# Expert stages of 127 and 47 tiles, and a woven order of VectorE's instructions in two other stages

## The chip, the cores and the metric

The kernel runs on one core of a Trainium2 chip, one launch for the whole computation. The metric is the device time in microseconds of one execution. A core has TensorE (matrix products into PSUM), VectorE and ScalarE (elementwise work), GpSimd, and DMA queues issued by SyncE and GpSimd. Each engine runs its own instructions in order; between engines, and where an instruction reads what the instruction just ahead of it on the same engine wrote, semaphores order them.

## What is computed

Two layers on x of shape (2, 2048, 256) in float32, 4096 tokens in all, each with a mixer and a mixture of experts, everything with a residual sum:

```python
x = x + L0_attn(layernorm(x))   # gated loop with a complex decay, group norm, FFN
x = x + L0_ffn(layernorm(x))    # 64 experts, top 2, width 512
x = x + L1_attn(layernorm(x))   # Mamba: 512 channels, 16 states, scan over time
x = x + L1_ffn(layernorm(x))    # 16 experts, top 1, width 512, and a shared expert

# in L0_attn: |a| and phase of a = x @ Wa, then a running product over time
a_c = sigmoid(abs(a_c)) * exp(1j * angle(a_c))
h_t = a_c_t * h_(t-1) + k_t * v_t;   y = q * h
# in L1_attn, for each channel d and state n
h = exp(dt * A) * h + (dt * x) * B;   y = sum_n h * C
```

## The kernel before

`build` runs stage after stage, each in a block with a barrier at its end: `gate_loop` (0 to 336 us), `gate_ffn_route` (to about 720), `expert_tiles` for layer 0 (to about 1430), `state_space` (to about 2595), `route`, and `expert_tiles` for layer 1. What stands here concerns three of them.

**Expert tiles.** `Routing` (455) gives each expert's tokens whole tiles of 128 rows: at most (T k + E 127) // 128 tiles, rounded up to a multiple of 4 in line 463, so 128 for 64 experts with 2 choices and 48 for 16 with 1. `expert_tiles` (1247) does the same for every tile: SyncE loads the 1.5 MB of weights of its expert (1303), GpSimd gathers 128 rows (1312), TensorE transposes them (1335), makes gate and up products (1345) and the down product of the tile before (1354), ScalarE and VectorE work on those, GpSimd scatters (1318). Tiles run in turns of 8: `steps` (1285) unrolls the first turn, loops over those between and unrolls the last. Four weight buffers, two of most others.

**Gate loop.** `gate_loop` (117) goes through 8 blocks of 512 time steps; every array of 256 channels is two halves c = 0, 1 of 128 channels by 512 steps. VectorE (main loop at the end of the function, 434 to 449) runs for block i, in this order: `half_tangent(i)` (372; sum, reciprocal, product), `states(i-1)` (395; products, four scans, products), `phase(i)` (383; sign, scan, rounding, subtraction), `kv_products(i+1)` (364), `squared_length(i+1)` (369), `outputs(i-1)` (416). In `half_tangent`, `phase` and `outputs` half 0 goes through all its operations, each waiting for the one ahead of it (`ch.link`, which marks and waits), before half 1 starts. ScalarE runs for block i: `decay` (290), `angle` (296; needs the tangent, `t_done`), `squares(i+1)` (252), `copy_k` (266), `sum_squares(i-1)` (313), `rotation(i)` (302 to 305; needs `turn_done`, the last operation of `phase` for that half, starts with half 0), `copy_q(i+1)` (272), `magnitude(i+1)` (280 to 284; the square root `mag_done` that `half_tangent(i+1)` waits for). Where it changes function it loads a table.

**State space.** `state_space` (1410) goes through 8 blocks of 512 time steps, four a batch entry, and in a block through 16 steps, one for each state n. The 512 channels are four chunks c of 128. A step, spread over the engines:

- TensorE: `spread(b, n)` (1633) brings row n of B into all partitions of the one PSUM buffer `bB`, once VectorE has done all products of the step before (`dbu_done`).
- VectorE: `half_step(b, n, half)` (1933), twice a step: one product `DBU = DTX * bB` of two chunks (1939), then two scans into `H` (1946), each group after a wait for the one ahead. `DBU` in PSUM has room for two chunks. Scans start from `c_h`, the state carried from the block before, but in blocks 0 and 4 from zero.
- ScalarE: `decays` (1800), one or two steps ahead.
- GpSimd: copies the last column of `H` to `c_h` (1551, if the next block needs it) and multiplies `H` by C (1556).
- TensorE: `add_up(b, n - 2)` (1643) sums that into `y`, 8 matmuls. `H` has 5 buffers.

Other work is written into fixed steps of this loop. TensorE prepares the next block: `turn` in step 0, `x_part` (1574) before and `convolve` (1599) after the `add_up` in steps 1, 2, 4, 5, `x_proj` in 7, `dt_proj` in 8 and 9; `z_part` in 11 and 12; `out_part` of the block before in 3 and 6. In its queue `spread(b, n + 1)` is the first instruction of iteration n. GpSimd does the next block's `low_part` (1524 to 1526) after its products 9 and 10, `step_size` (1532, 1534) after 11 and 12, and in step 2 `gate` (1540). VectorE has `add_skip` (1925) in step 2, `add_out` (1931) in 4 and 7, `split_bc` (1917 to 1920) in 8, each between the two halves. Block 0 has no block behind it, block 7 none to prepare.

Semaphores count: `dbu_done` and `scanned` go up by one a half step, so two a step.

## Time and profile before

| | us |
|---|---|
| median of 3 runs | 3134.0 |
| lowest, highest | 3131.38, 3134.49 |
| profiled execution | 3140.11 |
| its span, first to last instruction | 3138.4 |
| TensorE, VectorE, GpSimd, ScalarE busy | 2620.0, 1914.1, 1356.5, 1109.0 |
| mean granted TensorE clock | 0.914 of full speed |

The profile is of one execution, so sums are made against its own span. A row of a time line gives start, duration, engine, line, operation, result and operands, sizes, how many in a row, and in brackets for how long the engine stood idle before it and what ended that; equal instructions in a row are merged. [...] Names: `gl_` gate loop, `ss_` state space, `experts_` both expert stages.

### The profile page before, as it was taken

The page shows a single profiled execution, that of the slowest core. Times are in us where ns is not written, and L with a number is a line of the kernel's source. Part 1 is how long each engine was busy: PE and PEld are TensorE (multiplying, and loading weights), DVE is VectorE, ACT ScalarE, POOL GpSimd, SP SyncE. Part 2 cuts the span into 40 slices and gives each one's busy share as a digit, 9 for nine tenths or more (in the row PEclk, how much of TensorE's full clock was granted, in tenths as well). Part 3 has the DMA queues.
Part 4 walks back from the last instruction along what each step waited for, and adds up shares of the span by engine and source line. Part 5 has one row for each costly group of instructions (what it writes and reads, how often), then busy time and mean ns, then how long its engine had stood idle before and what let it go on. Part 6 is the DMA issues. An engine that isn't in the chain of part 4 may idle for free. (4 is left out here: it accounts for less than half of the span.)

```text
span 3138.4 us, 35727 instructions
## 1 busy us (share of the span) xinstructions
PE 2620.0 (83%) x12234; PEld 1788.8 (57%) x12234; DVE 1914.1 (61%) x3442; ACT 1109.0 (35%) x1793; POOL 1356.5 (43%) x855
## 2 busy tenths in 40 slices
PE   6773499956999999996688888888988687997998
PEld 3331377746999999994234333333433234666997
DVE  6999778851122112225998999989999994331111
ACT  6776122211111111112564654645555331221111
POOL 0000135543333333330377969778696850113332
PEclk9887699978999999997789899998989898998999
DMA  3000101007998999885001000010110101117996
GB/s 116 0 0 0 47 21 35 28 21 256 327 324 327 324 323 328 311 310 193 27 28 40 27 34 34 27 34 28 34 34 27 39 23 34 41 41 264 349 348 233
DMA packets 95734, 395.26 MB, mean 126 GB/s; under 512 B 21910, under 2 KB 49062, under 8 KB 73088
## 3 DMA queue, kind: packets, MB, share of 16 engines
q1 hardware_dynamic: 74016, 351.47, 31.8%
q0 software_dynamic: 21600, 42.37, 3.7%
q8 instruction: 55, 0.90, 0.1%
q14 instruction: 63, 0.52, 0.1%
HBM read 364.94 MB, written 39.29 MB: 129 GB/s over the span
## 5 line engine op out<-in xcount | busy, mean ns | idle before, releaser
L1556 POOL TENSOR_TENSOR ss_h<-ss_h,ss_cs 128x2048 f32<-128x2048 f32 x127 | 574.4, 4525 | 75.7 <-DVE ss_h L1946 67.6
L1643 PE MATMUL ss_y<-ss_h,all_ident 128*128 128x512 f32 x1016 | 516.2, 656 | 56.1 <-POOL ss_h L1556 56.1
L1401 DVE TENSOR_TENSOR experts_in<-experts_sil,experts_pU 128x512 f32<-128x512 f32 x176 | 120.9, 687 | 648.2 <-PE experts_pU L1345 624.6
L1946 DVE TENSOR_TENSOR_SCAN ss_h<-ss_da,ss_c_h,ss_dbu 128x512 f32<-128x512 f32 x384 | 470.8, 1268 | 7.1 <-ACT ss_da L1800 0.3
L1643 PEld LDWEIGHTS ss_y<-ss_h,all_ident 128*128 128x128 f32 x1016 | 211.4, 212 | 328.6 <-issue 258.0
L1800 ACT ACTIVATE ss_da<-ss_dt,ss_decay 128x512 f32<-128x512 f32 x512 | 326.7, 711 | 106.3 <-DVE ss_h L1946 65.5
L1939 DVE TENSOR_TENSOR ss_dbu<-ss_dtx,ss_bB 128x1024 f32<-128x1024 f32 x256 | 314.7, 1229 | 64.0 <-PE ss_bB L1633 37.5
L1345 PE MATMUL experts_pG<-experts_xt,experts_wa 128*128 128x128 f32 x2816 | 346.5, 277 | 1.7 <-DMA experts_wa<-in_w_all 1.6
L1345 PE MATMUL experts_pU<-experts_xt,experts_wa 128*128 128x128 f32 x2816 | 343.2, 275 | 0.0
L1345 PEld LDWEIGHTS experts_pG<-experts_xt,experts_wa 128*128 128x128 f32 x2816 | 331.5, 193 | 2.9 <-ACT experts_xt L1371 1.8
L1354 PE MATMUL experts_pY<-experts_wa,experts_in 128*128 128x256 f32 x1408 | 332.7, 379 | 0.0
L1345 PEld LDWEIGHTS experts_pU<-experts_xt,experts_wa 128*128 128x128 f32 x2816 | 328.6, 192 | 0.0
L1318 POOL DMA_INDIRECT moe_ys<-experts_y,moe_place x128 | 130.2, 1017 | 428.0 <-DVE experts_y L1394 422.5
L1371 ACT ACTIVATE experts_xt<-experts_pT 128x256 f32<-128x256 f32 x176 | 67.4, 383 | 604.1 <-PE experts_pT L1335 604.1
L1354 PEld LDWEIGHTS experts_pY<-experts_wa,experts_in 128*128 128x128 f32 x1408 | 254.2, 190 | 27.3
L218 PE MATMUL gl_bank<-gl_xt,gl_w 128*128 128x512 f32 x384 | 187.7, 650 | 69.9 <-ACT gl_xt L244 58.6
L1312 POOL DMA_INDIRECT experts_xr<-moe_rows,moe_token x176 | 169.9, 966 | 70.8 <-issue 54.6
L1380 ACT ACTIVATE experts_sil<-experts_pG 128x512 f32<-128x512 f32 x176 | 105.1, 597 | 258.2 <-PE experts_pG L1345 144.9
L218 PEld LDWEIGHTS gl_bank<-gl_xt,gl_w 128*128 128x128 f32 x384 | 78.6, 209 | 173.5 <-issue 98.1
L1633 PE MATMUL ss_bB<-ss_bc,ss_sel 128*128 128x512 bf16 x128 | 50.8, 396 | 123.7 <-DVE ss_dbu L1939 123.4
L1946 DVE TENSOR_TENSOR_SCAN ss_h<-ss_da,ss_dbu 128x512 f32<-128x512 f32 x128 | 149.2, 1207 | 2.4 <-ACT ss_da L1800 0.2
L579 POOL MEMSET gf_group<- 128x128 f32 x1 | 0.2, 204 | 337.0 <-POOLq L109 337.0
(388 smaller groups left out, 3723.9 us busy)
## 6 DMA issues: line engine op xcount, KB each, us to landing
experts_wa<-in_w_all SPq DMA_DIRECT2D x176, 1536.0 KB
ss_cs<-ss_c_rows SPq DMA_DIRECT2D x64, 512.0 KB, 3.6
ss_h<-moe_ys SPq DMA_DIRECT2D x5, 1024.0 KB, 7.9
all_x<-in_x SPq DMA_DIRECT2D x8, 512.0 KB, 9.1
gf_xb<-in_x SPq DMA_DIRECT2D x8, 512.0 KB, 3.9
moe_rows<-gf_rxn SPq DMA_DIRECT2D x8, 512.0 KB
moe_rows<-route_xn SPq DMA_DIRECT2D x8, 512.0 KB
moe_rows<-all_x SPq DMA_DIRECT2D x8, 512.0 KB, 3.2
```

The source lines that it names most:

```text
L218: mm = pe.matmul(bank[n % RING][:], W[:, k, f * D + c * P:f * D + (c + 1) * P], XT[:, k], start=(k == 0), stop=(k == KD - 1))
L1312: pool.indirect_dma_start(XR[t % TURN][:], None, r.rows, bass.IndirectOffsetOnAxis(ap=r.token[:, t:t + 1], axis=0))\
L1318: pool.indirect_dma_start(r.ys, to, Y[t % BUF][:], None, bounds_check=T * r.K - 1, oob_is_err=False)\
L1345: mm = pe.matmul(out[t.two][:, f * P:(f + 1) * P], w[t.w][:, k, f * P:(f + 1) * P], XT[t.two][:, k], start=(k == 0), stop=(k == KD - 1))
L1354: mm = pe.matmul(pY[t.two][:, 0:D], IN[t.two][:, f], WD[t.w][:, f], start=(f == 0), stop=(f == FS - 1))
L1380: nc.scalar.activation(SIL[t.two][:].rearrange("p f t -> p (f t)"), pG[t.two][:], ACT.Silu)\
L1401: nc.vector.tensor_tensor(IN[t.two][:].rearrange("p f t -> p (f t)"), SIL[t.two][:], pU[t.two][:], ALU.mult)\
L1556: pool.tensor_tensor(h[:], h[:], CS[q % 2][:, n % GROUP].unsqueeze(1).to_broadcast([P, CI, BT]), ALU.mult)\
L1643: mm = pe.matmul(y[:, c], ident[:], H[(b * N + n) % RING][:, c], start=(n == 0), stop=(n == N - 1))
L1800: ins = A_(DA[k % AHEAD][:, c], DT[b % 2][:, c], ACT.Exp, scale=DECAY[:, c, n:n + 1])
L1939: V.tensor_tensor(DBU[:], DTX[b % 2][:, part], bB[:].unsqueeze(1).to_broadcast([P, 2, BT]), ALU.mult)\
L1946: ins = V.tensor_tensor_scan(H[(b * N + n) % RING][:, c], DA[(b * N + n) % AHEAD][:, c], DBU[:, c % 2], first, ALU.mult, ALU.add)
```

## The change

Three edits. (1) The rounding up of the number of tiles goes: 127 and 47. `steps` unrolls a last turn of 7 tiles; the waits on what was stored count each buffer's own uses. (2) In the gate loop `half_tangent`, `phase` and `outputs` go through each operation for both halves before the next operation, and a wait is for a mark of the instruction two ahead or further; in `states` each scan and product waits for its own input instead of all for the last. `outputs` uses `KS[:, c]` in place of `KS[:, 0]` and `KS[:, 1]`. (3) In the state space stage a half step is two products of one chunk each and two scans, each scan waiting for its own product, each product for the scan that last read its half of `DBU`; `dbu_done` and `scanned` count four a step, and all who wait on them count so.

```diff
@@ -369,48 +369,64 @@
                 def half_tangent(i):
                     wait_freed(dve, i, AI_, 1)
-                    for c in range(KD):
+                    sums, inverse = [], []
+                    for c in BOTH:
                         wait_freed(dve, i, V_, c)
-                    for c in range(KD):
+                    for c in BOTH:
                         dve.wait_ge(s["mag_done"], i * KD + (c + 1))
-                        ch.link(V.scalar_tensor_tensor(KS[:, c], ARS[:, c], 1e-30, MAG[:, c], ALU.add, ALU.add))
-                        ch.link(V.reciprocal(TAN[:, c], KS[:, c]))
+                        sums.append(ch.mark(V.scalar_tensor_tensor(KS[:, c], ARS[:, c], 1e-30, MAG[:, c], ALU.add, ALU.add)))
+                    for c in BOTH:
+                        ch.wait(sums[c])
+                        inverse.append(ch.mark(V.reciprocal(TAN[:, c], KS[:, c])))
+                    for c in BOTH:
+                        ch.wait(inverse[c])
                         V.tensor_tensor(TAN[:, c], AIM[:, c], TAN[:, c], ALU.mult).then_inc(s["t_done"], 1)
-                        dve.wait_ge(s["t_done"], i * KD + (c + 1))
 
                 def phase(i):
                     dve.wait_ge(s["sgn_done"], i * KD + KD)
                     wait(dve, "trig_done", i * KD)
...
-                    for c in range(KD):
+                    signed, summed, whole = [], [], []
+                    for c in BOTH:
                         dve.wait_ge(s["atan_done"], i * KD + (c + 1))
-                        ch.link(V.tensor_tensor(PHI[:, c], PHI[:, c], SGN[:, c], ALU.mult))
+                        signed.append(ch.mark(V.tensor_tensor(PHI[:, c], PHI[:, c], SGN[:, c], ALU.mult)))
+                    for c in BOTH:
+                        ch.wait(signed[c])
+                        wait(dve, "turn_done", (i - 1) * KD + (c + 1))
                         first = 0.0 if starts_at(i) else WR[:, c, BT - 1:BT]
-                        ch.link(V.tensor_tensor_scan(PHI[:, c], PHI[:, c], NEG[:, c], first, ALU.add, ALU.add))
-                        ch.link(V.tensor_scalar(WR[:, c], PHI[:, c], ROUND, ROUND, ALU.add, ALU.subtract))
+                        summed.append(ch.mark(V.tensor_tensor_scan(PHI[:, c], PHI[:, c], NEG[:, c], first, ALU.add, ALU.add)))
+                    for c in BOTH:
+                        ch.wait(summed[c])
+                        whole.append(ch.mark(V.tensor_scalar(WR[:, c], PHI[:, c], ROUND, ROUND, ALU.add, ALU.subtract)))
+                    for c in BOTH:
+                        ch.wait(whole[c])
                         V.tensor_tensor(WR[:, c], PHI[:, c], WR[:, c], ALU.subtract).then_inc(s["turn_done"], 1)
-                        dve.wait_ge(s["turn_done"], i * KD + (c + 1))
 
                 def states(i):
                     kv, qs, a, sn, cs = (b[i % 2] for b in (KV, QS, A, SN, CS))
-                    for c in range(KD):
+                    inputs, scanned = [], []
+                    for c in BOTH:
                         wait_freed(dve, i, V_, c)
                         dve.wait_ge(s["trig_done"], i * KD + (c + 1))
...
                         wait(dve, "squared", i * KD * 2)
                         wait(dve, "y_done", i * KD)
-                        ch.mark(V.tensor_tensor(E1[:, c], kv[:, c], cs[:, c], ALU.mult))
-                        last = ch.mark(V.tensor_tensor(E2[:, c], kv[:, c], sn[:, c], ALU.mult))
-                    ch.wait(last)
+                        for e, part in ((E1, cs), (E2, sn)):
+                            inputs.append(ch.mark(V.tensor_tensor(e[:, c], kv[:, c], part[:, c], ALU.mult)))
                     dve.wait_ge(s["a_done"], i * KD + KD)
-                    for c in range(KD):
-                        for u, e in ((UR, E1), (UI, E2)):
+                    wait(dve, "u_done", i * KD)
+                    for c in BOTH:
+                        for n, (u, e) in enumerate(((UR, E1), (UI, E2))):
+                            ch.wait(inputs[c * 2 + n])
                             first = 0.0 if starts_at(i) else u[:, c, BT - 1:BT]
-                            last = ch.mark(V.tensor_tensor_scan(u[:, c], a[:, c], e[:, c], first, ALU.mult, ALU.add))
+                            scanned.append(ch.mark(V.tensor_tensor_scan(u[:, c], a[:, c], e[:, c], first, ALU.mult, ALU.add)))
                     wait_freed(dve, i, Q_, 1)
-                    ch.wait(last)
-                    for c in range(KD):
+                    for c in BOTH:
+                        ch.wait(scanned[c * 2])
                         ch.mark(V.tensor_tensor(E1[:, c], qs[:, c], UR[:, c], ALU.mult))
+                        ch.wait(scanned[c * 2 + 1])
                         V.tensor_tensor(E2[:, c], qs[:, c], UI[:, c], ALU.mult).then_inc(s["u_done"], 1)
 
                 def outputs(i):
...
                     if i + 2 < NB:
                             wait_freed(dve, i + 2, V_, c)
-                    for c in range(KD):
+                    parts, real, imag = [], [], []
+                    for c in BOTH:
                         ch.mark(V.tensor_tensor(ys_of(i, c), cs[:, c], E1[:, c], ALU.mult))
-                        ch.link(V.tensor_tensor(KS[:, 0], sn[:, c], E2[:, c], ALU.mult))
-                        ch.link(V.scalar_tensor_tensor(ys_of(i, c), ys_of(i, c), 1.0, KS[:, 0], ALU.mult, ALU.add, accum_out=sum_at(i, c, 0)))
-                        ch.mark(V.scalar_tensor_tensor(KS[:, 1], sn[:, c], 1.0, E1[:, c], ALU.mult, ALU.mult, accum_out=sum_at(i, c, 1)))
-                        V.scalar_tensor_tensor(KS[:, 0], cs[:, c], -1.0, E2[:, c], ALU.mult, ALU.mult,
+                        parts.append(ch.mark(V.tensor_tensor(KS[:, c], sn[:, c], E2[:, c], ALU.mult)))
+                    for c in BOTH:
+                        ch.wait(parts[c])
+                        real.append(ch.mark(V.scalar_tensor_tensor(ys_of(i, c), ys_of(i, c), 1.0, KS[:, c], ALU.mult, ALU.add,
+                                                                   accum_out=sum_at(i, c, 0))))
+                    for c in BOTH:
+                        ch.wait(real[c])
+                        imag.append(ch.mark(V.scalar_tensor_tensor(KS[:, c], sn[:, c], 1.0, E1[:, c], ALU.mult, ALU.mult,
+                                                                   accum_out=sum_at(i, c, 1))))
+                    for c in BOTH:
+                        ch.wait(imag[c])
+                        V.scalar_tensor_tensor(KS[:, c], cs[:, c], -1.0, E2[:, c], ALU.mult, ALU.mult,
                                                accum_out=SUMX[:, i * KD + c:i * KD + c + 1]).then_inc(s["y_done"], 1)
-                        dve.wait_ge(s["y_done"], i * KD + (c + 1))
-                        ch.wait(ch.n)
+                    dve.wait_ge(s["y_done"], i * KD + KD)
...
@@ -460,7 +484,6 @@
         m_ = Memory(nc, stack, tag)
         self.E, self.K, self.width = experts, k, width
         self.tiles = (T * k + experts * (P - 1)) // P
-        self.tiles += -self.tiles % 4
         self.room = T // P
...
-    assert N % TURN == 0 and TURN % BUF == 0
+    TURNS, REST = N // TURN, N % TURN
+    assert REST > 0 and TURN % BUF == 0
...
@@ -1286,11 +1310,11 @@
 
             for b in range(TURN):
                 body(Tile(0, b), b == 0, False)
-            with engine.Fori(1, N // TURN - 1) as q:
+            with engine.Fori(1, TURNS) as q:
                 for b in range(TURN):
                     body(Tile(q, b), False, False)
-            for b in range(TURN):
-                body(Tile(N // TURN - 1, b), False, b == TURN - 1)
+            for b in range(REST):
+                body(Tile(TURNS, b), False, b == REST - 1)
...
-                    pool.wait_ge(stored[b], 16 * (N // BUF))
+                    pool.wait_ge(stored[b], 16 * ((N - b + BUF - 1) // BUF))
...
-                        wait(pool, "scanned", (b * N + n + 1) * 2 - (1 if not prep and n == N - 1 else 0))
+                        wait(pool, "scanned", (b * N + n + 1) * CI - (2 if not prep and n == N - 1 else 0))
...
-                    wait(pe, "dbu_done", (b * N + n) * 2)
+                    wait(pe, "dbu_done", (b * N + n) * CI)
...
-                    wait(act, "scanned", (k - AHEAD + 1) * 2)
+                    wait(act, "scanned", (k - AHEAD + 1) * CI)
...
@@ -1931,20 +1955,20 @@
                     V.tensor_tensor(x, x, Q[:].rearrange("p (t d) -> p t d", d=D), ALU.add).then_inc(s["out_done"], 1)
 
                 def half_step(b, n, half):
-                    k = (b * N + n) * 2 + half
+                    step = b * N + n
+                    pair = (2 * half, 2 * half + 1)
                     wait(dve, "dtx_done", b * 2 + half + 1)
-                    wait(dve, "spread", b * N + n + 1)
-                    wait(dve, "scanned", k)
-                    part = slice(2 * half, 2 * half + 2)
-                    V.tensor_tensor(DBU[:], DTX[b % 2][:, part], bB[:].unsqueeze(1).to_broadcast([P, 2, BT]), ALU.mult)\
-                        .then_inc(s["dbu_done"], 1)
-                    wait(dve, "dbu_done", k + 1)
-                    wait(dve, "da_done", b * N + n + 1)
-                    wait(dve, "summed", b * N + n + 1 - RING)
-                    for c in (2 * half, 2 * half + 1):
+                    wait(dve, "spread", step + 1)
+                    for c in pair:
+                        wait(dve, "scanned", step * CI + c - 1)
+                        V.tensor_tensor(DBU[:, c % 2], DTX[b % 2][:, c], bB[:], ALU.mult).then_inc(s["dbu_done"], 1)
+                    wait(dve, "da_done", step + 1)
+                    wait(dve, "summed", step + 1 - RING)
+                    for c in pair:
+                        wait(dve, "dbu_done", step * CI + c + 1)
                         first = 0.0 if starts_at(b) else c_h[:, n, c:c + 1]
-                        ins = V.tensor_tensor_scan(H[(b * N + n) % RING][:, c], DA[(b * N + n) % AHEAD][:, c], DBU[:, c % 2], first, ALU.mult, ALU.add)
-                    ins.then_inc(s["scanned"], 1)
+                        V.tensor_tensor_scan(H[step % RING][:, c], DA[step % AHEAD][:, c], DBU[:, c % 2], first, ALU.mult, ALU.add)\
+                            .then_inc(s["scanned"], 1)
```

`BOTH` is `range(KD)`, both halves. In the loops of `phase` below, a scan is printed as SCALAR_TENSOR_TENSOR. VectorE in the gate loop, `phase` of one block, before:

```order
L388 TENSOR_TENSOR gl_phi<-gl_phi,gl_sgn 128x512
L390 SCALAR_TENSOR_TENSOR gl_phi<-gl_phi,gl_wr,gl_neg 128x512
L391 TENSOR_SCALAR gl_wr<-gl_phi 128x512
L392 TENSOR_TENSOR gl_wr<-gl_phi,gl_wr 128x512
L388 TENSOR_TENSOR gl_phi<-gl_phi,gl_sgn 128x512
L390 SCALAR_TENSOR_TENSOR gl_phi<-gl_phi,gl_wr,gl_neg 128x512
L391 TENSOR_SCALAR gl_wr<-gl_phi 128x512
L392 TENSOR_TENSOR gl_wr<-gl_phi,gl_wr 128x512
```

The same place now, with kv_products behind it:

```order
L395 TENSOR_TENSOR gl_phi<-gl_phi,gl_sgn 128x512 x2
L400 SCALAR_TENSOR_TENSOR gl_phi<-gl_phi,gl_wr,gl_neg 128x512 x2
L403 TENSOR_SCALAR gl_wr<-gl_phi 128x512 x2
L406 TENSOR_TENSOR gl_wr<-gl_phi,gl_wr 128x512 x2
L364 TENSOR_TENSOR gl_kv<-gl_ks,gl_bank 128x512 x2
```

The last operation of half 0 was the fourth of eight and is the seventh. VectorE in the state space stage, steps with an `add_out` (all_x) in them, before:

```order
L1939 TENSOR_TENSOR ss_dbu<-ss_dtx,ss_bB 128x1024
L1946 SCALAR_TENSOR_TENSOR ss_h<-ss_da,ss_c_h,ss_dbu 128x512 x2
L1931 TENSOR_TENSOR all_x<-all_x,ss_q 128x512
L1939 TENSOR_TENSOR ss_dbu<-ss_dtx,ss_bB 128x1024
L1946 SCALAR_TENSOR_TENSOR ss_h<-ss_da,ss_c_h,ss_dbu 128x512 x2
```

And now:

```order
L1964 TENSOR_TENSOR ss_dbu<-ss_dtx,ss_bB 128x512 x2
L1970 SCALAR_TENSOR_TENSOR ss_h<-ss_da,ss_c_h,ss_dbu 128x512 x2
L1955 TENSOR_TENSOR all_x<-all_x,ss_q 128x512
L1964 TENSOR_TENSOR ss_dbu<-ss_dtx,ss_bB 128x512 x2
L1970 SCALAR_TENSOR_TENSOR ss_h<-ss_da,ss_c_h,ss_dbu 128x512 x2
```

The product of two chunks has become two products; nothing changed its place. On TensorE, ScalarE, GpSimd and SyncE the order is as it was, apart from the one tile less.

## Rows read from the trace of the kernel before

**Rows 1.** The page: busy us, share of the span, instructions of each engine.
```profile
PE 2620.0 (83%) x12234; PEld 1788.8 (57%) x12234; DVE 1914.1 (61%) x3442; ACT 1109.0 (35%) x1793; POOL 1356.5 (43%) x855
```

**Rows 2.** Windows: start:end, length, busy us (count) per engine, granted clock, DMA share, GB/s.
```profile
900.00:1000.00 100.00, 100.00 (x764) 95.40 (x764) 20.01 (x36) 18.04 (x37) 36.16 (x38) 1.00 0.90 323
...
2900.00:3000.00 100.00, 100.00 (x760) 95.28 (x760) 20.54 (x37) 17.64 (x36) 35.70 (x36) 1.00 0.98 349
```

**Rows 3.** Time line of VectorE in the gate loop: start, us, line, operands, count.
```profile
205.76 0.68 DVE L369 TENSOR_TENSOR gl_sqr<-gl_sqr,gl_sqi 128x512 f32<-128x512 f32 x1
206.37 0.42 DVE L370 TENSOR_SCALAR gl_neg<-gl_ars 128x512 f32<-128x512 f32 x1
...
214.45 0.69 DVE L378 SCALAR_TENSOR_TENSOR gl_ks<-gl_ars,gl_sqr 128x512 f32<-128x512 f32 x1
215.18 3.35 DVE L379 RECIPROCAL gl_sqi<-gl_ks 128x512 f32<-128x512 f32 x1
...
233.76 0.68 DVE L388 TENSOR_TENSOR gl_phi<-gl_phi,gl_sgn 128x512 f32<-128x512 f32 x1
...
250.11 0.69 DVE L378 SCALAR_TENSOR_TENSOR gl_ks<-gl_ars,gl_sqr 128x512 f32<-128x512 f32 x1
```

**Rows 4.** Time line of ScalarE, same block of the gate loop.
```profile
237.04 0.63 ACT L302 ACTIVATE gl_phi<-gl_wr 128x512 f32<-128x512 f32 x1 [1.76 <-DVE gl_wr L392]
...
248.71 1.15 ACT L284 ACTIVATE gl_sqr<-gl_sqr 128x512 f32<-128x512 f32 x2
```

**Rows 5.** Time line of VectorE in the state space stage, one half step.
```profile
1863.41 1.23 DVE L1939 TENSOR_TENSOR ss_dbu<-ss_dtx,ss_bB 128x1024 f32<-128x1024 f32 x1
1864.68 2.45 DVE L1946 TENSOR_TENSOR_SCAN ss_h<-ss_da,ss_c_h,ss_dbu 128x512 f32<-128x512 f32 x2
1867.26 1.23 DVE L1939 TENSOR_TENSOR ss_dbu<-ss_dtx,ss_bB 128x1024 f32<-128x1024 f32 x1
```

**Rows 6.** Time line of VectorE, steps 1, 10 of block 1 and 0, 1 of block 2.
```profile
1658.16 1.23 DVE L1939 TENSOR_TENSOR ss_dbu<-ss_dtx,ss_bB 128x1024 f32<-128x1024 f32 x1 [0.51 <-PE ss_bB L1633]
...
1736.09 1.23 DVE L1939 TENSOR_TENSOR ss_dbu<-ss_dtx,ss_bB 128x1024 f32<-128x1024 f32 x1
...
1783.42 1.23 DVE L1939 TENSOR_TENSOR ss_dbu<-ss_dtx,ss_bB 128x1024 f32<-128x1024 f32 x1 [0.71 <-PE ss_bB L1633]
...
1793.18 1.23 DVE L1939 TENSOR_TENSOR ss_dbu<-ss_dtx,ss_bB 128x1024 f32<-128x1024 f32 x1 [2.20 <-PE ss_bB L1633]
```

**Rows 7.** Time line of TensorE, block 1, steps 2 to 7.
```profile
1673.48 0.38 PE L1633 MATMUL ss_bB<-ss_bc,ss_sel 128*128 128x512 bf16 x1 [1.13 <-DVE ss_dbu L1939]
...
1682.28 0.38 PE L1633 MATMUL ss_bB<-ss_bc,ss_sel 128*128 128x512 bf16 x1
...
1708.70 0.38 PE L1633 MATMUL ss_bB<-ss_bc,ss_sel 128*128 128x512 bf16 x1
```

**Rows 8.** Time line of TensorE, end of block 1.
```profile
1776.88 6.23 PE L1643 MATMUL ss_y<-ss_h,all_ident 128*128 128x512 f32 x8 [3.84 <-POOL ss_h L1556]
...
1786.17 6.70 PE L1643 MATMUL ss_y<-ss_h,all_ident 128*128 128x512 f32 x8 [2.85 <-POOL ss_h L1556]
```

**Rows 9.** Time line of GpSimd, same stretch.
```profile
1772.31 4.51 POOL L1556 TENSOR_TENSOR ss_h<-ss_h,ss_cs 128x2048 f32<-128x2048 f32 x1
```

**Rows 10.** Windows again: the first addition of rows 8, and a stretch after it.
```profile
1776.00:1783.00 7.00, 6.12 (x9) 2.48 (x9) 6.50 (x6) 4.02 (x8) 6.84 (x5) 0.57 0.00 0
1800.00:1830.00 30.00, 28.21 (x76) 13.72 (x75) 29.09 (x27) 13.13 (x22) 22.61 (x13) 1.00 0.11 36
```

**Rows 11.** Time line of TensorE, start of block 4: the spread of step 1.
```profile
2057.26 0.38 PE L1633 MATMUL ss_bB<-ss_bc,ss_sel 128*128 128x512 bf16 x1
```

**Rows 12.** Time line of VectorE, start of block 4: step 1.
```profile
2059.61 1.23 DVE L1939 TENSOR_TENSOR ss_dbu<-ss_dtx,ss_bB 128x1024 f32<-128x1024 f32 x1
```

**Rows 13.** The tile ss_dbu on VectorE, block 7 from step 1: counts and starts.
```profile
L1939 DVE TENSOR_TENSOR ss_dbu<-ss_dtx,ss_bB x30: 1223/1230/1230, 2462.7 to 2577.7; 128x1024 f32<-128x1024 f32 x30
```

**Rows 14.** The tile ss_dbu, whole run: what VectorE waited for.
```profile
  PE ss_bB L1633: 37.5, 32
```

13 lines of the change are left out of this document (7 added, 6 removed).

## Prediction

> **What bounds the kernel now.** I read the page first: no engine fills the span, TensorE is at 83% and VectorE at 61% [rows 1], so the share of each stage decides. The table by stretches then separates them. In both expert stages TensorE is busy all the time at the full granted clock while VectorE has a fifth of it [rows 2]: there TensorE is the bound. For the gate loop and the state space stage the time line of VectorE is the view: its rows follow one another almost without a wait, so VectorE looks like the bound of both. What matters for this change is how far that stays so once VectorE is quicker, and for that I read what ScalarE, TensorE and GpSimd do between two marks of VectorE.
>
> **The expert tiles.** A tile issues 42 matmuls in the loops of lines 1332 to 1355 (2 transposes, 16 gate, 16 up, 8 down). 764 of them start per 100 us in the first stage and 760 in the last [rows 2], 42 x 100 / 764 = 5.5 us a tile. One tile goes from each stage: 11.0 us. The loop counts stay the same (only the last, unrolled turn is 7 long instead of 8). No other work covers this, since TensorE has no gap; the last tile's copy and scatter still stand at the end, as before. The bounds are narrow: the DMA moves 323 to 349 GB/s beside it, and if DMA and not TensorE ended the last stage, 48 loads against 47 would give the same 1/48. I keep 11.0, between 10 and 12.
>
> **What a broken chain of waits is worth.** Two VectorE instructions that don't wait for each other start 0.61 us apart though the first lasts 0.68: they overlap by 0.08 (205.76 to 206.37). Where the second waits for the first they start 0.73 apart (214.45 to 215.18) [rows 3]. So a wait for one's predecessor costs 0.12 us. [...]
>
> **Gate loop, VectorE's side.** Of a block the change removes 6 such waits in half_tangent, 2 in states, 8 in phase and 5 in outputs: 21 x 0.12 = 2.5 us of the 35.66 from one half_tangent to the next (214.45 to 250.11). If VectorE alone set the pace, 8 blocks would give 20 us.
>
> **Gate loop, ScalarE's side.** It doesn't. ScalarE's rotation begins with the first half's turn; today that is done early, because half 0 goes through all four operations before half 1 begins: ScalarE starts at 237.04, 3.28 after the start of phase at 233.76. It waited for this, 1.76 us [rows 4], and from there to the first square root (248.71, ending 0.6 later) it runs without a gap for 12.3 us, through rotation, copy_q and magnitude. The next half_tangent needs that root, ready at 249.3, and starts at 250.11: only 0.8 us of slack. After the change the turn of half 0 is the seventh of eight operations: two multiplies 1.20, two scans 2.37 (the pair of [rows 5] lasts 2.45, less 0.08), two roundings 0.67 (0.42 less 0.08 each), the last subtraction 0.68, and 0.1 of signalling, 5.0 us. The root then comes 5.0 + 12.3 + 0.1 = 17.4 after the start of phase, and VectorE, which has its own work done after 16.35 less 13 x 0.12, 14.8, waits some 2.6 us for it, a new wait. Today that stretch is 250.11 - 233.76 = 16.35 [rows 3]. So a block changes by +1.05 here and by -0.72 and -0.24 in half_tangent and states: +0.1. Six periods give +0.6. Only the last block has no ScalarE behind it (28 links, 3.4 us off). The first is held by TensorE and ScalarE. Sum for the stage: -2.8 us, between +2 and -6.
>
> **State space, VectorE's side.** A half step is 3.85 us now (1863.41 to 1867.26): one product 128x1024 and two scans, each group waited for [rows 5]. New: two products 128x512 at 0.60, two scans 2.37, together 3.58; no wait is for the direct predecessor any more. The split costs 1.20 against about 1.15 for an unlinked single product, which is in the 3.58. Saved 0.27 a half step, 0.54 a step; 256 halves are 69 us of VectorE time. The bound below is zero, the one above 69.
>
> **How much of it arrives.** A block has 16 steps and takes 133 us; I split it at three marks of block 1 and 2.
>
> From step 1 to the end of step 9 it is 77.9 us (1658.16 to 1736.09) [rows 6]. The product of step n+1 needs TensorE's spread(n+1), which stands in TensorE's queue behind x_part, add_up and convolve of the block ahead. spread of step 4 at 1682.28 has waited for nobody; it comes 8.8 us after that of step 3, and the one of step 7 another 26.4 later [rows 7]: 8.8 a step against VectorE's 7.7. This chain doesn't shorten. Its start, which VectorE releases after three half steps, comes 0.5 us earlier (3 x 0.27, less 0.06 because two products end later than one long one did, less some 0.2 because add_skip between them breaks a link already); of what follows step 7 only three half steps (after the split of B and C, which waits for TensorE and ScalarE) shorten, 3 x 0.27. Together 1.3 us.
>
> From the end of step 9 to step 1 of the next block it is 57.1 us (1736.09 to 1793.18). Here GpSimd runs without a gap: it has the products of steps 9 to 15 and the step sizes of the next block to do. Product 12 ends at 1776.8, TensorE adds it up in 6.23 us, step 0 starts at 1783.42 after a wait; product 13, 6.70 us, step 1 at 1793.18 after 2.20 us of wait [rows 6, 8, 9]. [...] Counted from the end of step 9 nothing in this chain depends on VectorE's pace; a faster VectorE waits longer. Gain 0.
>
> So 1.3 us in each of blocks 0 to 6, 9.1. Block 0 has no work of a block before it and gains about 1.0 more. From block 3 to 4 no state is carried, GpSimd is less late, and step 1 starts at 2059.61 although its spread was there at 2057.26 + 0.4 [rows 11, 12]: some 1.6 more. Block 7 prepares nothing, so VectorE is the bound: from 2462.7 on 15 steps x 0.54 = 8.1 [rows 13], less an estimated 1.1 for TensorE, which has z_part to do in steps 11 and 12, 7.0. Sum 18.7. The 37.5 us that VectorE waited for the spread in this stage [rows 14] will rise to some 80.
>
> **Sum.** 11.0 + 2.8 + 18.7 = 32.5 us against the profiled span, 3138.4 to 3105.9. The profiled execution took 3140.1, 6.1 above the median of the three runs, so I take the difference over: 3134.0 - 32.5 = 3101.5.
>
> **Rivals.** (a) VectorE stays the bound everywhere: 11 + 20 + 69 off, 3034. The dense rows of VectorE speak for it; against it are ScalarE's gapless 12.3 us, the spreads that waited for nobody and GpSimd's gapless burst. Partly right (the queues of TensorE slide more than I worked out), 3070 to 3089. Chance 0.13. (b) Less arrives: the new wait in the gate loop is a microsecond a block longer, or the satisfied waits on one's own scans are not free; then the state space gives block 7 alone, about 3134 - 11 - 7 + 0 to 6, 3112 to 3125. Chance 0.14. (c) Slower: no VectorE operation overlaps the one ahead in the new order, so each pays the linked price, 0.73 for a product and 1.31 for a scan (half of 3.85 - 1.23, the product gone). [...] A half step is then 4.08, 0.23 more. It decides once six steps of VectorE, 49 us, exceed the 47.3 from the end of step 9 to the next step 0: +1.7 there and +1.3 in the rest of seven blocks, +7 in block 7, and in the gate loop the turn comes 0.8 later still, 6 x 1.8 = 11. 21 + 7 + 11 - 11 = +28, 3162. The overlap in [rows 3] speaks against it. Chance 0.04. [...] Chance 0.03. (e) The gains cancel exactly: 0.01.
>
> **How the numbers follow.** The forecast has 0.65, with its own range 3090 to 3111 (the stage sums' bounds, +4 and -3 in the gate loop, 7 either way in the state space). (a) 0.13, (b) 0.14, (c) and (d) 0.07, (e) 0.01. The range 3087 to 3116 leaves out most of (a) and (b) and all of (c) and (d), together 0.2. A measurement of this kernel can tell 0.2%, 6.3 us, from no change. Slower: (c) and (d), 0.06, the last 0.01 of them ending within 0.2%; same 0.02; faster 0.92.
>
> **What would show it.** Tiles: the expert stages 5.5 us shorter each. Links: products at 0.60 to 0.61 and a half step of 3.58 in block 7; if it is 3.85 or more, (c). Gate loop: a wait of VectorE for gl_sqr of about 2.6 us in blocks 2 to 7, and a period of 35.7; if it is 33.1 without wait, (a). State space: 76.6 and 57.1 us for the two stretches, waits for ss_bB near 80 us. [...]

## The result, and the profile after

The changed kernel takes 3096.3 us (median; 3091.9 to 3097.9), the kernel before 3133.6 beside it: ratio 0.988, 95% interval 0.9863 to 0.9897. That is 37.3 us off where the forecast had 32.5. The profiled execution of after is its fastest, 3091.9 us, and that of before lies above its median, so the two traces differ by 48.8. By stages (us, from the traces; the marks are the last write of the gate loop's sums, the first and last gate matmul of an expert stage, the first product and the last scan of the state space stage):

| stage | before | after | difference | forecast |
|---|---|---|---|---|
| gate loop | 335.9 | 330.0 | -5.9 | -2.8 |
| next stage, not changed, up to the first expert matmul | 395.4 | 389.3 | -6.1 | 0 |
| first expert stage | 703.5 | 698.2 | -5.3 | -5.5 |
| state space, first product to last scan | 1058.9 | 1035.2 | -23.7 | -18.7 |
| last expert stage | 262.5 | 256.2 | -6.3 | -5.5 |

The 6.1 us of the stage that was not changed are no gain: in the fourteen profiles of this study it takes 389.2 to 395.8 us, whatever kernel it stands in (395.3 and 395.8 in two of the fastest), and the profile of before had one of the long ones. Other stages move less between profiles: the state space stage is 1058.9 us in two kernels that have the old half step and 1056.2 in a third (gate_only below), so differences of 1 to 3 us between two stages of single profiles are not read as an effect.

The page, TensorE and VectorE, which answer to [rows 1]; VectorE has 252 instructions more and 40 us less busy time, TensorE two tiles less:

```profile
PE 2583.6 (84%) x12150; PEld 1768.7 (57%) x12150; DVE 1874.4 (61%) x3694; ACT 1104.7 (36%) x1789; POOL 1352.2 (44%) x851
```

The windows in both expert stages, as in [rows 2], same columns. TensorE has no gap and 764 matmuls per 100 us (764 and 760 before), so a tile costs what it did:

```profile
800.00:900.00 100.00, 100.00 (x764) 95.41 (x764) 19.99 (x36) 17.82 (x37) 36.24 (x37) 1.00 0.91 323
...
2850.00:2950.00 100.00, 100.00 (x764) 95.40 (x763) 19.93 (x36) 17.98 (x37) 36.19 (x37) 1.00 0.96 351
```

The time line of VectorE in the gate loop, the block of [rows 3]: from one half_tangent to the next 35.43 us (212.82 to 248.25), the new wait in front of it, and the woven phase at 230.92, in pairs:

```profile
212.82 1.29 DVE L381 SCALAR_TENSOR_TENSOR gl_ks<-gl_ars,gl_sqr 128x512 f32<-128x512 f32 x2 [2.67 <-ACT gl_sqr L284]
...
230.92 1.28 DVE L395 TENSOR_TENSOR gl_phi<-gl_phi,gl_sgn 128x512 f32<-128x512 f32 x2
232.12 2.45 DVE L400 TENSOR_TENSOR_SCAN gl_phi<-gl_phi,gl_wr,gl_neg 128x512 f32<-128x512 f32 x2
...
248.25 1.29 DVE L381 SCALAR_TENSOR_TENSOR gl_ks<-gl_ars,gl_sqr 128x512 f32<-128x512 f32 x2 [2.67 <-ACT gl_sqr L284]
```

ScalarE in the same block, as in [rows 4]: its rotation starts 5.00 us after phase, its root 11.57 after that, with no wait between:

```profile
235.92 0.63 ACT L302 ACTIVATE gl_phi<-gl_wr 128x512 f32<-128x512 f32 x1 [1.75 <-DVE gl_wr L406]
...
247.49 1.15 ACT L284 ACTIVATE gl_sqr<-gl_sqr 128x512 f32<-128x512 f32 x2
```

The state space stage, one half step in block 7 on VectorE (as [rows 5]): 3.54 us from product to product, 1.17 for the two products and 2.37 for the two scans, in place of 1.27 and 2.58:

```profile
2431.62 1.26 DVE L1964 TENSOR_TENSOR ss_dbu<-ss_dtx,ss_bB 128x512 f32<-128x512 f32 x2
2432.79 2.44 DVE L1970 TENSOR_TENSOR_SCAN ss_h<-ss_da,ss_c_h,ss_dbu 128x512 f32<-128x512 f32 x2
2435.16 1.26 DVE L1964 TENSOR_TENSOR ss_dbu<-ss_dtx,ss_bB 128x512 f32<-128x512 f32 x2
```

The four marks of block 1 (as [rows 6]): 76.50 us from step 1 to the end of step 9, then 56.01 to step 1 of block 2:

```profile
1636.15 1.30 DVE L1964 TENSOR_TENSOR ss_dbu<-ss_dtx,ss_bB 128x512 f32<-128x512 f32 x2 [0.78 <-PE ss_bB L1657]
...
1712.65 1.27 DVE L1964 TENSOR_TENSOR ss_dbu<-ss_dtx,ss_bB 128x512 f32<-128x512 f32 x2
...
1759.30 1.29 DVE L1964 TENSOR_TENSOR ss_dbu<-ss_dtx,ss_bB 128x512 f32<-128x512 f32 x2 [0.80 <-PE ss_bB L1657]
...
1768.66 1.29 DVE L1964 TENSOR_TENSOR ss_dbu<-ss_dtx,ss_bB 128x512 f32<-128x512 f32 x2 [2.18 <-PE ss_bB L1657]
```

What VectorE waited for in front of ss_dbu, whole run (37.5 us in [rows 14]):

```profile
  PE ss_bB L1657: 67.5, 40
```

TensorE at the end of block 1 (as [rows 8]). It still waits for GpSimd's products, and its additions still run slow, but 5.34 and 5.40 us long, where they were 6.23 and 6.70:

```profile
1753.65 5.34 PE L1667 MATMUL ss_y<-ss_h,all_ident 128*128 128x512 f32 x8 [4.06 <-POOL ss_h L1580]
...
1762.95 5.40 PE L1667 MATMUL ss_y<-ss_h,all_ident 128*128 128x512 f32 x8 [3.75 <-POOL ss_h L1580]
```

### The profile page after: what moved, and what is told of

Its sections match the earlier page's. It is cut to its first block and busy times, and to the rows that moved or that the text cites. A ratio compares the mean times of both kernels' runs of the same rounds, so it can differ in the third digit from the quotient of the medians.

```text
span 3089.6 us, 35759 instructions
## 1 busy us (share of the span) xinstructions
PE 2583.6 (84%) x12150; PEld 1768.7 (57%) x12150; DVE 1874.4 (61%) x3694; ACT 1104.7 (36%) x1789; POOL 1352.2 (44%) x851
## 5 line engine op out<-in xcount | busy, mean ns | idle before, releaser
L1964 DVE TENSOR_TENSOR ss_dbu<-ss_dtx,ss_bB 128x512 f32<-128x512 f32 x512 | 325.7, 681 | 67.8 <-PE ss_bB L1657 67.5
L218 PE MATMUL gl_bank<-gl_xt,gl_w 128*128 128x512 f32 x384 | 182.8, 639 | 70.2 <-ACT gl_xt L244 70.2
L1336 POOL DMA_INDIRECT experts_xr<-moe_rows,moe_token x174 | 168.1, 966 | 70.2 <-issue 54.0
## 6 DMA issues: line engine op xcount, KB each, us to landing
ss_h<-moe_ys SPq DMA_DIRECT2D x5, 1024.0 KB, 7.9
```

The costliest lines, as they stand in the source:

```text
L218: mm = pe.matmul(bank[n % RING][:], W[:, k, f * D + c * P:f * D + (c + 1) * P], XT[:, k], start=(k == 0), stop=(k == KD - 1))
L1336: pool.indirect_dma_start(XR[t % TURN][:], None, r.rows, bass.IndirectOffsetOnAxis(ap=r.token[:, t:t + 1], axis=0))\
L1964: V.tensor_tensor(DBU[:, c % 2], DTX[b % 2][:, c], bB[:], ALU.mult).then_inc(s["dbu_done"], 1)
```

## The experiments

The state space stage of every kernel in one table (us; from its profile). "First" is the sum over blocks 0 to 6 of the stretch from step 1 to the end of step 9, "second" that of the stretch from there to step 1 of the next block; the ratio is to the kernel before, run beside it on the same chip. "Half step" is the median of block 7. Before's own median moved between 3133.6 and 3139.8 from one set of runs, and one chip, to the next, so ratios are compared and not times.

| kernel | half step | first | second | block 7 | stage | ratio (95%) |
|---|---|---|---|---|---|---|
| before | 3.85 | 540.8 | 391.9 | 118.7 | 1058.9 | 1 |
| after | 3.54 | 530.5 | 387.6 | 110.1 | 1035.2 | 0.988 (0.9863 to 0.9897) |
| tiles_only | 3.85 | 540.7 | 391.9 | 118.7 | 1058.9 | 0.9968 (0.9955 to 0.998) |
| gate_only | 3.85 | 539.3 | 390.9 | 118.5 | 1056.2 | 0.9985 (0.9976 to 0.9994) |
| state_only | 3.54 | 533.1 | 387.7 | 110.1 | 1037.9 | 0.9931 (0.9918 to 0.9945) |
| phase_halves | 3.54 | 530.6 | 387.6 | 110.1 | 1035.3 | 0.9857 (0.9841 to 0.9872) |
| split_linked | 4.01 | 551.7 | 396.2 | 123.3 | 1078.9 | 1.001 (0.9999 to 1.0021) |
| all_linked | 4.57 | 608.6 | 445.1 | 139.9 | 1202.3 | 1.0403 (1.0373 to 1.0433) |
| nolow_before | 3.85 | 544.1 | 377.9 | 118.7 | 1048.3 | one run |
| nolow_after | 3.54 | 531.5 | 354.0 | 111.0 | 1003.4 | one run |
| warm_before | 3.85 | 541.4 | 382.2 | 118.6 | 1049.7 | 1.0009 (0.9999 to 1.0019) |
| warm | 3.54 | 530.0 | 383.0 | 110.1 | 1030.1 | 0.99 (0.9884 to 0.9917) |
| halves_warm | 3.54 | 531.1 | 380.4 | 110.1 | 1028.6 | 0.9828 (0.9814 to 0.9841) |
| halves_low | 3.54 | 529.0 | 377.9 | 110.1 | 1024.0 | 0.9809 (0.9796 to 0.9823) |

### Each part alone

Three kernels, each the kernel before with one part of the diff.

> Before, with 127 and 47 expert tiles as the one edit. The forecast's theory (TensorE without a gap sets the pace of both expert stages): 5.5 us off each stage, 11.0 in all, 3134 to 3123; gate loop and state space unchanged (period 35.66 and 1059 us from the first product to the last scan). Rival (DMA ends the stage, the tile lay beside other work): 0 to 5 us off, and the expert stages' lengths differ by less than 5.5 each.

> Before, with the woven half_tangent, states, phase and outputs of the gate loop alone. The forecast's theory: the turn of half 0 comes later, ScalarE's chain sets the block, period 35.7, a new wait of VectorE for gl_sqr of 2.6 us, 2.8 us off in all (up to 6, as the trace of after has it). Rival: part of the gate loop's gain or of the 6 us seen in the unchanged stage behind it belongs to this edit (buffers or queues carried over); then the total falls by 9 to 12 us and the stage from the gate loop's end to the first expert tile is 389 us here too, and 395 in the other two single parts.

> Before, with the new half step of the state space stage alone. The forecast's theory: half step 3.55 to 3.58 in block 7, the stretch from step 1 to the end of step 9 1.3 us shorter, the other stretch bound by GpSimd, 18.7 us off; the trace of after had 23.8. Expected here 19 to 24 us off the stage and off the whole. Rival (the gain in the stage hangs on where the other parts put it): under 15 or over 28.

Measured, beside a median of 3134.9 for before: 3125.0, 3129.9 and 3111.6 us, so 9.9, 5.1 and 23.3 us off. Their sum is 38.3, against 37.3 for the whole change: within their intervals, some 4 us each, the parts don't lean on one another. The expert stages became 5.1 and 6.2 us shorter in tiles_only alone, the gate loop 6.3 in gate_only alone, the state space stage 21.0 in state_only alone. What state_only lacks against after lies in block 0: its first stretch is 72.7 us in state_only, 72.5 in before and 70.2 in after. Why it differs between two kernels with the same stage was not looked into. The rival of the second text falls too: the stage behind the gate loop took 389.2 us in gate_only, but 391.2 and 390.7 in the other two, which don't touch the gate loop.

### Is it the woven phase that ScalarE pays for?

```diff
-        signed, summed, whole = [], [], []
         for c in BOTH:
             dve.wait_ge(s["atan_done"], i * KD + (c + 1))
-            signed.append(ch.mark(V.tensor_tensor(PHI[:, c], PHI[:, c], SGN[:, c], ALU.mult)))
-        for c in BOTH:
-            ch.wait(signed[c])
...
+            ch.link(V.tensor_tensor(PHI[:, c], PHI[:, c], SGN[:, c], ALU.mult))
             first = 0.0 if starts_at(i) else WR[:, c, BT - 1:BT]
+            ch.link(V.tensor_tensor_scan(PHI[:, c], PHI[:, c], NEG[:, c], first, ALU.add, ALU.add))
+            ch.link(V.tensor_scalar(WR[:, c], PHI[:, c], ROUND, ROUND, ALU.add, ALU.subtract))
```

> After, but with the phase of the gate loop in its old order (half 0 through all four operations, each waiting for the one ahead, then half 1); half_tangent, states and outputs stay woven. The forecast's theory (the woven phase makes ScalarE start late and VectorE wait for its root): half 0's turn comes 3.3 us after the start of phase again, the wait of 2.67 us for gl_sqr goes to under 0.5, the period falls from 35.6 to 34.1 (35.66 less 13 broken waits of 0.12), six or seven periods, less 1 us in the last block: 9 us faster than after, 3087. Rival (another engine holds the period at 35.6 anyway): the wait moves to another place of VectorE and the gate loop stays at 330 us, or is longer by the 8 linked waits, 1 us a block, 338.

Measured: 3088.5 us (3086.7 to 3091.1); the gate loop takes 322.6 us in place of 330.0. The time line of VectorE in phase_halves, the same block as above: no wait in front of half_tangent, and 33.86 us to the next (207.50 to 241.36).

```profile
225.61 0.68 DVE L394 TENSOR_TENSOR gl_phi<-gl_phi,gl_sgn 128x512 f32<-128x512 f32 x1
226.32 1.29 DVE L396 TENSOR_TENSOR_SCAN gl_phi<-gl_phi,gl_wr,gl_neg 128x512 f32<-128x512 f32 x1
...
241.36 1.29 DVE L381 SCALAR_TENSOR_TENSOR gl_ks<-gl_ars,gl_sqr 128x512 f32<-128x512 f32 x2
```

And ScalarE's: it starts the rotation 3.43 us after phase and finds the turn done, and its root (240.60, the first half 0.6 later) comes just as VectorE arrives at 241.36.

```profile
229.04 0.62 ACT L302 ACTIVATE gl_phi<-gl_wr 128x512 f32<-128x512 f32 x1
...
240.60 1.15 ACT L284 ACTIVATE gl_sqr<-gl_sqr 128x512 f32<-128x512 f32 x2
```

So the wait of 2.67 us was made by the order of the eight operations of phase. Eight waits for one's predecessor put back, which cost VectorE 1.0 us a block (6.46 us from the start of phase to kv_products, 5.43 in after), made the loop 7.4 us shorter, since they let the engine behind it start 1.6 us earlier. The other two kernels with the old phase have gate loops of 321.6 and 322.3 us, and the five others with the woven one 329.3 to 330.4. By the whole kernel the gain is less sure, since the intervals of the two ratios (0.9841 to 0.9872 and 0.9863 to 0.9897) touch.

### What a wait costs, and what the split costs

```diff
-                        wait(dve, "scanned", step * CI + c - 1)
+                        wait(dve, "scanned", step * CI + 2 * half)
...
-                        wait(dve, "dbu_done", step * CI + c + 1)
+                        wait(dve, "dbu_done", step * CI + 2 * half + 2)
```

> After, with the half step's two products and two scans kept, but with the old waits: both products wait for both scans ahead of them, both scans wait for both products. The forecast's theory (the gain is the broken waits, the split of the product costs almost nothing): half step 3.85 to 3.9 again, steps of 7.7 to 7.8 in block 7, stage of 1059 to 1068 us, so 24 to 33 us slower than after. Rival (the gain comes from two short products in place of one long one, by form and not by order): half step stays near 3.55 and the stage at 1035.

all_linked adds to that, in front of each product and each scan, a wait for the instruction right ahead (`dbu_done` at `step * CI + c`, `scanned` at `step * CI + c`).

> After, with every one of the half step's four instructions waiting for the one ahead of it. This puts rival (c) of the prediction into the kernel: each product costs 0.73 and each scan 1.31, half step 4.08 to 4.1, step 8.2. By the prediction's working the stage is 28 us longer than in before (1059 to 1087), 52 longer than in after. If a linked wait is free once it is met (the rival), the half step stays at 3.55.

VectorE in split_linked, block 7: 1.42 us here (1.43 as a median) from the products to the scans, 2.58 from there to the next products.

```profile
2489.90 1.28 DVE L1964 TENSOR_TENSOR ss_dbu<-ss_dtx,ss_bB 128x512 f32<-128x512 f32 x2
2491.32 2.45 DVE L1970 TENSOR_TENSOR_SCAN ss_h<-ss_da,ss_c_h,ss_dbu 128x512 f32<-128x512 f32 x2
2493.90 1.29 DVE L1964 TENSOR_TENSOR ss_dbu<-ss_dtx,ss_bB 128x512 f32<-128x512 f32 x2
```

And in all_linked: 1.70 and 2.87, with 0.20 us of wait for its own predecessor in each group.

```profile
2605.88 1.50 DVE L1965 TENSOR_TENSOR ss_dbu<-ss_dtx,ss_bB 128x512 f32<-128x512 f32 x2 [0.20 <-DVE ss_h L1972]
2607.58 2.66 DVE L1972 TENSOR_TENSOR_SCAN ss_h<-ss_da,ss_c_h,ss_dbu 128x512 f32<-128x512 f32 x2 [0.20 <-DVE ss_dbu L1965]
2610.45 0.69 DVE L1965 TENSOR_TENSOR ss_dbu<-ss_dtx,ss_bB 128x512 f32<-128x512 f32 x1 [0.20 <-DVE ss_h L1972]
```

In block 7 (medians) the same four instructions take 3.54 us in after, 1.18 from the products to the scans and 2.36 back, and 4.01 in split_linked, 1.43 and 2.58; before has 3.85. So the gain came with the waits and not with the split product. The two waits for one's predecessor that split_linked puts back cost 0.25 and 0.22 us, against 0.12 (0.73 less 0.61) for the one in [rows 3].

The records show why. In the half steps of these kernels, of several waits written in front of an instruction, the first stands on the instruction itself; the others stand on a semaphore instruction of their own (0.02 or 0.05 us long), ahead of it on VectorE's queue (the rows above leave these out; their records are under the line of the helper that writes the wait, L1463 in before and L1487 in the others). Medians over the state space stage, from one operation's end to the next one's start:

| link stands on | run, place | end to start, us |
|---|---|---|
| the instruction itself | before, product to scans | 0.04 |
| a semaphore instruction with one wait | all_linked, product to product and scan to scan | 0.10 |
| a semaphore instruction with two waits | before, scans to product; split_linked, both places | 0.13 |
| the first of two semaphore instructions | all_linked, product to scan and scan to product | 0.20 |
| nothing (no link) | after, both places | -0.09 and -0.08 |

In the first row and the last the semaphore instruction, which has no link in it, runs beside the operation ahead: in the half step of [rows 5] it starts 0.04 us behind that operation's start, in the one of after above (2431.62) 0.12 and 0.13, and the next operation of after still starts 0.09 or 0.08 us before the end of the one ahead, as the second product (0.09) and the second scan (0.08) do, which have no semaphore instruction in front. With a link in it the semaphore instruction starts 0.04 us after the predecessor's end in before and split_linked. Before has one link of each kind: in front of the scans `dbu_done` is written first, and the scan starts 0.04 us behind the product's end; in front of the product `scanned` is written last, and it starts 0.13 behind the scan's end.

So split_linked is not the half step of before with nothing but a split product. It keeps the order of waits of after, `dbu_done` last, and its scans pay the dearer link too. Of the 0.16 us that it takes from products to scans over before (1.43 against 1.27), 0.10 is that. The split itself costs some 0.06: two products end 1.29 us after the start of the first, one long one 1.23 after its own. That is near the forecast's 0.05. The dearer link explains why the half step missed its expectation (3.85 to 3.9) by 0.1; the same kernel with `dbu_done` written first, some 3.9 by these numbers, an estimate, was not run. The stage came out 20.0 us longer than before, the whole kernel only 2.9, since it keeps the other two parts of the change.

all_linked has still more of these instructions (my edit put two waits on VectorE's own semaphores in front of an instruction), and every link in it is of the dearer kind, 0.10 or 0.20 us from one operation's end to the next one's start, so its 4.57 prices rival (c) too high: it is 143 us longer than before in the stage, where the prediction had 28. That linking everything is slower than before is shown for this form of it; what rival (c) would cost with each link on its instruction wasn't measured.

So the same four instructions took 3.54, 4.01 and 4.57 us with different waits (after, split_linked, all_linked).

### Does GpSimd set the second stretch?

Both kernels without the low part, a correction of rounding that these two kernels leave out:

```diff
-                        if prep and n in (9, 10):
-                            low_part(b + 1, n - 9)
```

> Before, without GpSimd's low_part (the correction of exp's rounding; six instructions of 128x1024 a block, 16.7 us; the result is less exact). Theory (GpSimd's chain sets the stretch from the end of step 9 to step 1 of the next block): without it VectorE's own pace is left, 7 steps of 7.7, 54 us in place of 56 to 57 in blocks 1 to 6. Rival (that stretch is VectorE's or TensorE's anyway): no change.

> After, without GpSimd's low_part. Theory: the stretch falls to VectorE's 7 steps of 7.08, 49.6 to 50.5 us, 4 us under the same cut in before, where after and before as they are differ by 0.6 on average; so with GpSimd out of the way the woven half step brings 24 + 7 x 3.6, 49 us, in the stage. Rival (TensorE, or ScalarE's decay, sets that stretch once VectorE is faster): it stays over 53 and the two cuts differ by less than 1.5 a block.

Measured, in one run each (3122.6 and 3062.7 us): the second stretches fell by 14.0 us in before (2.0 a block) and by 33.6 in after (4.8 a block), to 54.0 and 50.6 on average; the two stages now differ by 44.9 us, where they differ by 23.7 with GpSimd's work in place. Block 1 has 49.54, seven steps of 7.08. TensorE in nolow_after at the end of block 1: at the spread it waits for VectorE, and for GpSimd no longer.

```profile
1751.60 3.59 PE L1665 MATMUL ss_y<-ss_h,all_ident 128*128 128x512 f32 x8
1758.46 0.38 PE L1655 MATMUL ss_bB<-ss_bc,ss_sel 128*128 128x512 bf16 x1 [3.27 <-DVE ss_dbu L1962]
```

So GpSimd's chain holds back some 21 us of what the half step saves. The first stretches didn't move (530.5 and 531.5), as the theory of TensorE's queue has it. 44.9 is 4 short of the 49 expected, nearly all of it block 5, whose stretch took 53.94 in place of 50: there VectorE waited 3.38 us for the spread of step 11, which stands behind other matmuls in TensorE's queue, and 0.79 for a decay of ScalarE in step 12. With GpSimd out of the way TensorE and ScalarE are the next bounds in places.

### Where the second stretch shortened all the same

The forecast had nothing for this stretch except 1.6 us from block 3 to 4. It lost 4.3. Block by block (us), beside the length of TensorE's addition of product 13, which stands right ahead of the spread that step 1 waits for:

| block | before | its addition 13 | after | its addition 13 |
|---|---|---|---|---|
| 1 | 57.10 | 6.70 | 56.00 | 5.40 |
| 2 | 55.75 | 5.40 | 54.29 | 3.70 |
| 3 | 54.82 | 3.70 | 54.73 | 5.40 |
| 4 | 55.69 | 5.29 | 56.27 | 6.50 |
| 5 | 57.12 | 6.76 | 54.28 | 3.70 |

In all but block 3 the stretch follows the addition. At equal additions the new half step saves nothing here: with 5.40 us the stretch is 55.75 us in before (block 2; 55.77 in block 6) and 56.00 in after (block 1; 55.96 in block 6). The pattern is no accident of one execution: the sum of the second stretches is 387.6 or 387.7 us in after, phase_halves and state_only, 391.9 in before and tiles_only, 390.9 in gate_only. The windows over this addition in before (block 1), and in after (blocks 1 and 2), show the same eight matmuls at granted clocks of 0.54, 0.68 and 1.00:

```profile
1786.20:1792.80 6.60, 6.60 (x9) 2.68 (x10) 4.62 (x4) 0.00 (x0) 6.44 (x4) 0.54 0.24 79
```
```profile
1762.90:1768.30 5.40, 5.35 (x9) 2.22 (x10) 3.58 (x5) 0.00 (x0) 5.24 (x4) 0.68 0.28 97
1895.40:1899.20 3.80, 3.75 (x9) 1.68 (x10) 3.80 (x5) 0.00 (x0) 3.72 (x2) 1.00 0.42 138
```

To hold the clock, matmuls that nobody reads fill TensorE's wait for GpSimd:

```diff
+                        if n in (14, 15):
+                            wait(pe, "z_done", (b + 1) * CI)
+                            for _ in range(6):
+                                pe.matmul(Q[:], ident[:], WI[:, 0, 0:BT], start=True, stop=True)
```

> Before, plus six matmuls of 128x512 into the free PSUM tile ss_q ahead of TensorE's additions of products 12 and 13 in every block (nothing reads them). Theory (these additions end the stretch from the end of step 9 to step 1, and they take 5.2 to 6.8 us in place of 3.7 because TensorE stood 3 to 4 us ahead of them and its granted clock fell): the additions take 3.7 in all blocks, the stretch is 54.0 to 54.5 us in each of blocks 1 to 6 in place of 54.8 to 57.1, 8 to 13 us off. Rival (the matmuls come at the low clock too, or the clock falls whatever TensorE does): they take 0.9 us each, additions start 1 to 2 us late, the stretch grows to 58 and the time by 7 to 15 us.

> After, plus the same six matmuls ahead of the additions of products 12 and 13. Theory: additions of 3.7, the stretch 54.0 to 54.5 in each of blocks 1 to 6 as in the same edit of before, so that what after gained over before in that stretch (4.3 us over seven blocks, of which the forecast had nothing) was TensorE's clock and no work saved; 6 to 9 us faster than after, 3087 to 3090. Rival: as for the edit of before, 7 to 15 us slower; or the stretch keeps a difference of 0.6 a block between the two kernels, and then VectorE's pace is in it.

Measured: 3137.8 and 3103.5 us. In the stage the edit gave 9.2 and 5.1 us, and TensorE shows the additions of products 12 and 13 at 3.6 in every block of warm_before and at 3.6 to 3.7 in warm (here warm, end of block 1):

```profile
1759.97 5.31 PE L1722 MATMUL ss_q<-ss_wi,all_ident 128*128 128x512 f32 x12
1765.12 3.60 PE L1667 MATMUL ss_y<-ss_h,all_ident 128*128 128x512 f32 x8
```
```profile
1765.20:1768.60 3.40, 3.40 (x10) 1.40 (x9) 2.21 (x2) 0.00 (x0) 3.32 (x3) 1.00 0.19 67
```

The total missed, by an error of mine. Six such matmuls take 5.3 us, more than TensorE's 4 us of wait. And I had put them into block 7 as well, where TensorE isn't waiting for GpSimd (no gap ahead of its additions there in after): the first expert matmul of the last stage came 289.0 us behind the last scan in warm and 277.1 in after (286.8 and 275.9 in warm_before and before). With the clock held (1.00 over this addition, the window above), the second stretches are 382.2 us with the old half step and 383.0 with the new one: the 4.3 us that after had over before are gone. By itself that would not prove that they were the clock, because in warm_before TensorE never stands between these matmuls and additions, so the added matmuls set their distance there (8.80 us from one addition to the next, 9.3 in before). With the comparison at equal additions above, it agrees: in the blocks that carry state, the 4.3 us were TensorE's clock and no work saved. What decides which addition meets the lower clock is not shown: in after product 13 is added in 5.40 us at 0.68 behind a wait of 3.75 in block 1, and in 3.70 at 1.00 behind 3.44 in block 2.

Block 3 is the other way round. There work was saved and the clock took it. In before step 1 of block 4 waits for nobody, behind an addition of 3.70 us. In after it waits 2.14 us for a spread that stands behind an addition of 5.40. TensorE's row, then VectorE's:

```profile
2025.48 5.40 PE L1667 MATMUL ss_y<-ss_h,all_ident 128*128 128x512 f32 x8 [3.47 <-POOL ss_h L1580]
...
2031.18 1.30 DVE L1964 TENSOR_TENSOR ss_dbu<-ss_dtx,ss_bB 128x512 f32<-128x512 f32 x2 [2.14 <-PE ss_bB L1657]
```

In halves_warm (below), where that addition takes 3.70 again, the wait is 0.45 and the stretch 53.07 us, against 54.82 in before:

```profile
2021.50 3.70 PE L1660 MATMUL ss_y<-ss_h,all_ident 128*128 128x512 f32 x8 [1.67 <-POOL ss_h L1573]
...
2025.51 1.29 DVE L1962 TENSOR_TENSOR ss_dbu<-ss_dtx,ss_bB 128x512 f32<-128x512 f32 x2 [0.45 <-PE ss_bB L1650]
```

### Two kernels that beat both

halves_warm is phase_halves with fewer such matmuls (two, three, four ahead of the additions of products 11, 12 and 13) and none in block 7.

> phase_halves, plus matmuls of 128x512 into the free tile ss_q ahead of the additions of products 11, 12 and 13: two, three and four (0.88 us each at the full clock, by the run warm), and not in block 7. In the run warm six took 5.3 us, more than TensorE's gap of 4, and those of block 7 delayed the end. Theory (the second addition's clock ends the stretch): additions 12 and 13 take 3.6 to 3.7 in every block and start no later than product 13 allows, the stretch is 54.0 to 54.5 us in blocks 1 to 6, 8 us faster than phase_halves (3088.5), 3080 to 3083, and 6 to 8 us of it in the stage (1035.3 to 1028). Rival (the start of the stretch slides by what the end gains, or the added matmuls still stand in the way): within 3 us of phase_halves.

halves_low is phase_halves with three of GpSimd's six instructions a block on VectorE:

```diff
+                def low_part_v(b):
+                    ch = Chain(dve, s["low"], (b - 1) * 3)
+                    e, u = DTX[b % 2][:, 0:2], DT[b % 2][:, 0:2]
...
+                    ch.link(V.tensor_scalar(DBU[:], e, 1.0, 1.0, ALU.add, ALU.subtract))
+                    ch.link(V.tensor_tensor(DBU[:], e, DBU[:], ALU.subtract))
+                    ch.link(V.tensor_tensor(u, u, DBU[:], ALU.add))
```

> phase_halves, with half of GpSimd's low_part (three of six instructions a block, 8.4 us) moved to VectorE, between the halves of step 10, on the scratch tile ss_dbu. VectorE has 67 us of waits for TensorE in the stage and does the three in some 3.4 us. Theory (GpSimd sets the stretch): GpSimd is 8.4 us less late, VectorE's own pace of 49.6 to 50.6 us (the run nolow_after) plus 3.4 becomes the bound, 53 to 54 in place of 55.4 on average, 9 to 14 us faster than phase_halves, 3075 to 3080. Rival (VectorE is already as tight there as GpSimd, or the additions' clock and not GpSimd's products holds the stretch): 0 to 3 us faster, or up to 10 slower.

Measured: 3085.2 us (ratio 0.9828) and 3079.8 us (0.9809), beside a median of 3139.8 for before in these runs. Against phase_halves' 0.9857 that is some 9 and 15 us. The stage of halves_warm is 6.7 us shorter, as expected (the total is 2 us over its expectation), though single additions met a lower clock again (5.40 us at 0.68 for product 13 in block 2, whose stretch is 56.04). halves_low gives 11.2: its second stretches are 53.3 to 54.8. VectorE sets them in blocks 2 and 3, where it waits for nobody, and waits 0.4 to 2.6 us in each of the others; it now does the three in 3.78 us (from 1714.08 to the next product at 1717.86):

```profile
1714.08 1.23 DVE L1957 TENSOR_SCALAR ss_dbu<-ss_dtx 128x1024 f32<-128x1024 f32 x1
1715.34 1.23 DVE L1958 TENSOR_TENSOR ss_dbu<-ss_dtx,ss_dbu 128x1024 f32<-128x1024 f32 x1
1716.60 1.22 DVE L1959 TENSOR_TENSOR ss_dt<-ss_dt,ss_dbu 128x1024 f32<-128x1024 f32 x1
1717.86 1.29 DVE L1968 TENSOR_TENSOR ss_dbu<-ss_dtx,ss_bB 128x512 f32<-128x512 f32 x2
```

Both together were not tried.

## Why the prediction was right, and where not

**The bound of each stage** was read rightly in all four. The three parts were put at 11.0, 2.8 and 18.7 us; alone they measured 9.9, 5.1 and 23.3.

**Expert tiles**: 5.5 us each, measured 5.1 to 6.3. Right.

**Gate loop**. The new wait was put at 2.6 us and is 2.67; the chain from phase to the next half_tangent at 17.4, and is 17.33. The term that was mis-sized is the price of the waits that went from half_tangent and states: 0.96 us by 0.12 each, where the stretch from half_tangent to phase shrank by 1.21 (19.31 to 18.10). Three of the eight cost more than 0.12: the one behind the four scans, whose link is on a semaphore instruction, 0.19 (1.30 us from the start of the last scan to that of the product, 1.12 in after), and two at the reciprocals and the products behind them 0.18 each (3.39 from the second reciprocal to its product and 0.73 from there on, 3.21 and 0.55 in after). So the period is 35.43 here and not 35.7. Six periods shrank by 0.2 each, where the forecast had +0.1: 1.9 of the missing 3.1 us. The last block gave 3.8 (forecast 3.4), and the first with the start before it 0.7 (forecast 0).

**A wait's price**. 0.12 from one pair of [rows 3] holds about where the linked instruction carries the wait itself: the eight links of phase cost 0.13 each (6.46 less 5.43 us in the gate loop of phase_halves and after). Where a semaphore instruction carried it, it was 0.19 behind the four scans of states and 0.22 and 0.25 in split_linked. The half step forecast (3.58, measured 3.54) came out all the same, and not by luck: its sum never used that price. It was made of starts of unlinked instructions, 1.20 for two products and 2.37 for two scans, and they measured 1.18 and 2.36. The split, put at 0.05, costs some 0.06.

**First stretch** of the state space: the forecast had 10.1 us over blocks 0 to 6 (9.1 and the 1.0 of block 0), measured 10.3, of which block 0 has 2.3; in state_only block 0 gained nothing, so its part is not shown to be the half step's. Its length was put at 76.6 and is 76.5. Here TensorE's queue is the bound, as said.

**Second stretch**: said to be bound by GpSimd and unchanged. The bound is shown by the runs without the low part. What the sum had wrong is TensorE's slow additions, which it took as fixed numbers (6.23, 6.70) from one block. They differ from block to block, 3.7 us at a granted clock of 1.00 to 6.8 at 0.54 in before. That gave the 4.3 us that the sum didn't have, and it hid the 1.6 us from block 3 to 4 (54.82 to 54.73): the forecast's reading, GpSimd less late and VectorE the bound there, was right, but the addition ahead of it took 5.40 us in place of 3.70, and where it took 3.70 again, in halves_warm, the stretch was 1.75 us shorter than in before.

**Block 7**: 7.0 forecast, 8.6 measured. A step shrank by 0.62 us (7.70 to 7.08) and not by 0.54, which is 1.2 of the missing 1.6; the other 0.4 is TensorE, which took 0.7 of the 9.3 and not 1.1. Step 0 of block 0, which the sum left out, gave 0.6. The waits for ss_bB rose to 67.5 us, not to 80. Part of it is the stretches that came out shorter; and VectorE's other waits in the stage (those over 0.15 us), which the forecast left out, rose from 6.3 to 13.8 us.

**Rivals.** (a) would have needed VectorE as the only bound; in the runs without GpSimd's low part, it is the bound of most of the second stretch. (c) was named rightly as the slower side; the form of it that was run costs 143 us and not 28, and the form that was priced was not run. (b) did not happen: the wait in the gate loop is what was forecast. Nor did (d), the same chain made longer by a low granted clock in steps 1 and 2 of a block too: the matmuls of the additions in steps 1 to 7 stay at 0.59 us each in blocks 1 to 6 of after (0.70 the longest).

**The total.** 37.3 us against 32.5 is close with no large errors that cancel: the tiles came a little under their forecast, the gate loop and the state space stage over theirs, by 2.3 and 4.6 us as measured alone. But part of the gain, the 4.3 us of the second stretch, came for a reason that was not forecast, TensorE's clock.

## What to carry to other kernels

When a wait between neighbours on one engine is removed by weaving two halves, ask which result the next engine needs first and keep that half's chain short: here the order that was slower for VectorE by 1 us a block made the stage 7.4 us faster. Price a removed wait at the place itself: here it was 0.12 or 0.13 us with the link on the instruction ([rows 3], phase_halves against after) and 0.19 to 0.25 with the link on a semaphore instruction ahead of it (states, split_linked against after), and in the half steps the wait written first stood on the instruction. And where an engine's freed time doesn't arrive, measure the next one in the chain by cutting its work; moving half of GpSimd's correction to VectorE, which then waited, was worth 11 us in the stage here.

## What the hardware showed that I had not expected

VectorE's semaphore instructions without a link ran beside the operation ahead: in after the scans started 0.09 us before the end of the product ahead of them, with such an instruction in front. With a link in it, one of them brought 0.07 to 0.10 us over a wait on the instruction itself (0.10 us from one operation's end to the next one's start in all_linked, 0.13 in split_linked, in place of 0.04 from product to scans in before). The same four instructions took 3.54 us with no link, 4.01 with two on such instructions and 4.57 with every one linked.

TensorE's additions of products 11 to 13 (128x512) took 3.6 or 3.7 us in before and after where the granted clock over them was 1.00, and up to 6.76 where it was 0.54 (product 13 in block 5 of before). In blocks 0 to 6 of these two kernels the ones over 5 us came after TensorE had stood 1.97 to 5.37 us, but others took 3.70 after up to 3.44. In after the addition of product 13 took 5.40 us behind 3.75 in block 1 and 3.70 behind 3.44 in block 2, and the stretches of the two blocks, 56.00 and 54.29, differ by the same 1.7 us. With the wait filled by matmuls the additions of products 12 and 13 took 3.6 or 3.7 us in warm and warm_before, at a price: six of them took 5.3 us, more than the wait of some 4 that they were to fill.
